# Routing and layer norms in pieces, weight copies step by step, a ring of seven, and one reciprocal for each head

### What does this kernel compute?

```python
qkv = x @ W_attn + b_attn                       # x (8, 512, 128)
att = einsum('bhqd,bhkd->bhqk', q, k) / sqrt(8) # 16 heads, causal
probs = softmax(att)
fire = sigmoid(st * (probs - thr))
mod = probs * (fire + lk * (1 - fire))
mod = mod / (sum(mod) + 1e-8)
x = layernorm(x + (mod @ v) @ W_proj + b_proj)
h = x @ W_in + b_in
probs = softmax(h @ W_gate + b_gate)            # 8 experts, the best 2
route = best two of probs, divided by their sum
mid = relu(h @ W1[e] + b1[e])                   # 128 -> 512
eout = mid @ W2[e] + b2[e]                      # 512 -> 128
x = layernorm(x + (sum of route * eout) @ W_out + b_out)
```

### Which lines change?

Seven things change together. Every head gets one reciprocal of four sums, at its fourth step, and GpSimd makes the four divisions in a row from there. The statistics and the application of both layer norms, the choice of experts and the giving of places are split into pieces in successive steps, with wider lags between the parts of a batch's end. The copies of expert weights, the load of `w2s` and the two clearings of scratch are issued at single steps instead of all ahead of step 0. The ring of expert weights has seven slots for four. The counts of places are copied out of PSUM, so that the bank comes free first. Expert tiles, scatters and gathers have other steps, above all in the tail.

```diff
-WRING = 4
+WRING = 7
-YT_TURN, PROJ, LN1_AT, POW1_AT, LN1B_AT, T1T, HROW, HT, GATE, POS = 77, 79, 80, 81, 83, 84, 86, 88, 92, 96
-SLOTS_AT, SCATTER_AT, T1B_AT = 97, 101, 116
+YT_TURN, PROJ, STATS1_AT, POW1_AT, LN1B_AT, T1T, HROW, HT, GATE = 77, 79, 81, 83, 85, 88, 90, 92, 94
+CHOOSE_AT, POS, PLACES_AT = 95, 102, 103
+SLOTS_AT, SCATTER_AT, T1B_AT = 108, 110, 116
+W2S_AT, W_ROWS_AT, W_ROWS_EVERY, CLEAR_AT = 20, 34, 6, (26, 84)
-MOE_FIRST = [136, 296, 424, 520, 555]
-MOE_EVERY = [8, 5, 4, 1.5, 1]
-SCATTER_EVERY = [4, 4, 4, 2, 0.25]
-GATHER_EVERY = [4, 4, 4, 2, 2, 1, 1, 0.5]
+MOE_FIRST = [145, 305, 433, 519, 569]
+MOE_EVERY = [8, 5, 3.7, 1.5, 1]
+SCATTER_EVERY = [4, 4, 4, 1.2, 0.25]
+GATHER_EVERY = [4, 4, 4, 2, 2, 0.5, 0.5, 0.5]
+TAIL_AMONG = 13
+for i in range(TILES[NS - 2]):
+    U[TILE0[NS - 2] + i] = 519 + 3 * i if i < TAIL_AMONG else 519 + 2 * TAIL_AMONG + i
-ZT_LAG, OUT_LAG, LN2_LAG, POW2_LAG, LN2B_LAG = 2, 4, 5, 6, 8
+ZT_LAG, OUT_LAG, STATS2_LAG, POW2_LAG, LN2B_LAG = [[wide if Z_AT[b] < B * STEPS else close for b in range(B)]
+                                                   for wide, close in ((4, 2), (6, 4), (8, 6), (10, 7), (12, 8))]
...
-            sp.dma_start(w2s[:, :, :], w2.rearrange("e (c p) d -> p (e c) d", p=P)).then_inc(s_big, 16)
-            sp.dma_start(w_dram[:, :, W_UP:W_DOWN], w1).then_inc(s_wrow, 16)
...
+                if s == W2S_AT:
+                    sp.dma_start(w2s[:, :, :], w2.rearrange("e (c p) d -> p (e c) d", p=P)).then_inc(s_big, 16)
...
+                e, r = divmod(s - W_ROWS_AT, W_ROWS_EVERY)
+                if r == 1 and 0 <= e < E:
+                    sp.dma_start(w_dram[e, :, W_UP:W_DOWN], w1[e]).then_inc(s_wrow, 16)
+                    sp.dma_start(w_dram[e, :, W_DOWN:W_NB].rearrange("p (c d) -> p c d", d=C),
+                                 w2[e].rearrange("(c p) d -> p c d", p=P)).then_inc(s_wrow, 16)
+                if s in CLEAR_AT:
+                    sp.dma_start(x_dram[CLEAR_AT.index(s)].rearrange("(n p) c -> p n c", p=P),
+                                 osb[:, 0:1, :].to_broadcast([P, MOST, C])).then_inc(s_clear, 16)
...
-                pool.wait_ge(s_rden, 2 * h + i // 2 + 1)
+                pool.wait_ge(s_rden, h + 1)
...
-                if sub == 0 and 0 < h <= B * H:
-                    normalise(h - 1, 2)
-                    normalise(h - 1, 3)
-                if sub == 2 and h < B * H:
-                    normalise(h, 0)
-                    normalise(h, 1)
+                if sub == 3 and h < B * H:
+                    for i in range(NT):
+                        normalise(h, i)
...
-            def reciprocal_den(h, half):
-                dve.wait_ge(s_exp, NT * h + 2 * half + 2)
-                cols = slice(2 * half, 2 * half + 2)
-                v.reciprocal(rden[:, h % ERING, cols], den[:, h % ERING, cols]).then_inc(s_rden, 1)
+            def reciprocal_den(h):
+                dve.wait_ge(s_exp, NT * (h + 1))
+                v.reciprocal(rden[:, h % ERING, :], den[:, h % ERING, :]).then_inc(s_rden, 1)
...
+                for part in range(1, 7):
+                    b = batch_at(s, CHOOSE_AT + part)
+                    if b is not None:
+                        choose_experts(b, part)
+                for part in range(1, 6):
+                    b = batch_at(s, PLACES_AT + part)
+                    if b is not None and b == SETS[SET_OF[b]][-1]:
+                        give_places(SET_OF[b], part)
...
-                if sub == 2 and h < B * H:
-                    reciprocal_den(h, 0)
-                if sub == 0 and 0 < h <= B * H:
-                    reciprocal_den(h - 1, 1)
+                if sub == 3 and h < B * H:
+                    reciprocal_den(h)
```

More of the change, by code:

```diff
@@ L91 @@
         free = GATHER[b] + int(2 * NT * GATHER_EVERY[b])
-Z_AT = {b: GATHER[b] + int(2 * NT * GATHER_EVERY[b]) + 2 for b in range(B)}
-ZT_LAG, OUT_LAG, LN2_LAG, POW2_LAG, LN2B_LAG = 2, 4, 5, 6, 8
+Z_AT = {}
+for b in range(B):
+    Z_AT[b] = max(GATHER[b] + int(2 * NT * GATHER_EVERY[b]) + 2, Z_AT[b - 1] + 6 if b else 0)
+ZT_LAG, OUT_LAG, STATS2_LAG, POW2_LAG, LN2B_LAG = [[wide if Z_AT[b] < B * STEPS else close for b in range(B)]
+                                                   for wide, close in ((4, 2), (6, 4), (8, 6), (10, 7), (12, 8))]
 SCATTERED_AT = [STEPS * bs[-1] + SCATTER_AT + int(2 * NT * len(bs) * SCATTER_EVERY[g]) for g, bs in enumerate(SETS)]
-END = Z_AT[B - 1] + LN2B_LAG + 2
+END = Z_AT[B - 1] + LN2B_LAG[B - 1] + 3
 def misc_table():
@@ L109, in misc_table @@
                      (at + VPROJ, 2, "v", b + 1)]
-        uses += [(Z_AT[b] + ZT_LAG, 6, "zT", b), (Z_AT[b] + OUT_LAG, 6, "out", b)]
+        uses += [(Z_AT[b] + ZT_LAG[b], 6, "zT", b), (Z_AT[b] + OUT_LAG[b], 6, "out", b)]
     for g, bs in enumerate(SETS):
@@ L264, in build @@
         picked = sb("picked", [P, 2 * NT + 1, E], BF16)
+        counts = sb("counts", [P, 2 * NT + 1, E])
         past = sb("past", [P, E, NT * 2])
@@ L430, in load_expert @@
                 if k == 0:
-                    sp.wait_ge(s_wrow, 16 * (E + 3))
+                    sp.wait_ge(s_wrow, 16 * (2 * E + 2))
                 if k >= WRING:
@@ L498, in _ @@
                         load_stack(b, 1)
+                if s == W2S_AT:
+                    sp.dma_start(w2s[:, :, :], w2.rearrange("e (c p) d -> p (e c) d", p=P)).then_inc(s_big, 16)
+                if s == W_ROWS_AT:
+                    sp.wait_ge(s_vc, 2)
+                    sp.dma_start(w_dram[:, :, W_NB:W_C2].rearrange("e p c -> p e c"),
+                                 nb1[:, :].rearrange("p (e c) -> p e c", c=NC)).then_inc(s_wrow, 16)
+                e, r = divmod(s - W_ROWS_AT, W_ROWS_EVERY)
[6 more added lines that the diff above has]
+                                 osb[:, 0:1, :].to_broadcast([P, MOST, C])).then_inc(s_clear, 16)
                 if s == C2_AT + 2:
@@ L513, in _ @@
                 for b in range(B):
-                    if s == Z_AT[b] + LN2B_LAG + 1:
-                        sp.wait_ge(s_ln2, b + 1)
+                    if s == Z_AT[b] + LN2B_LAG[b] + 2:
+                        sp.wait_ge(s_ln2, NT * (b + 1))
                         sp.dma_start(out_t[b], osb[:, :, :]).then_inc(s_out, 16)
@@ L613, in _ @@
                 if b is not None:
-                    pool.wait_ge(s_ln1, b + 1)
+                    pool.wait_ge(s_ln1, NT * (b + 1))
                     if b >= TBRING:
@@ L662, in _ @@
                             .then_inc(s_z, 1)
-                    if s == Z_AT[b] + POW2_LAG:
+                    if s == Z_AT[b] + POW2_LAG[b]:
                         pool.wait_ge(s_var[1], b + 1)
@@ L755, in _ @@
                             .then_inc(misc_emptied, 1)
-                b = batch_at(s, GATE + 1)
+                b = batch_at(s, CHOOSE_AT + 1)
                 if b is not None:
@@ L849, in link @@
                 dve.wait_ge(s_chain, links[0])
[L851 to L859, removed]
@@ L861, in layernorm_apply, with chained, chain, layernorm_stats @@
-            def layernorm_apply(dst, which, b, done):
+            def chained():
+                dve.wait_ge(s_chain, links[0])
+            def chain(ins):
+                links[0] += 1
+                ins.then_inc(s_chain, 1)
+            def layernorm_stats(which, part):
+                if part == 0:
+                    v.memset(ve[which][:, :], 0.0)
+                    for n in range(NT):
+                        ins = v.bn_stats(bn[which][:, n, :], res[which][:, n, :])
+                    chain(ins)
+                if part == 1:
+                    chained()
+                    for n in range(NT):
+                        ins = v.bn_aggr(mv[which][:, n, :], bn[which][:, n, :])
+                    link(ins)
+                    v.tensor_scalar(ve[which][:, :], mv[which][:, :, 1], LN_EPS, None, ALU.add).then_inc(s_var[which], 1)
@@ L862, in layernorm_apply @@
+            def layernorm_apply(dst, which, b, done, part):
                 dve.wait_ge(s_rstd[which], b + 1)
[L863 to L866, removed]
+                for n in (2 * part, 2 * part + 1):
+                    v.scalar_tensor_tensor(dst[:, n, :], res[which][:, n, :], mv[which][:, n, 0:1],
+                                           rstd[which][:, n:n + 1].to_broadcast([P, C]), ALU.subtract, ALU.mult)\
+                        .then_inc(done, 1)
@@ L868, in flat @@
             def flat(t):
                 return t.rearrange("p n c -> p (n c)")
[L871 to L901, removed]
@@ L903, in give_places @@
-            def give_places(m):
-                n = NT * len(SETS[m])
[L906 to L912, removed]
-                                     edges[:, 0:n].unsqueeze(1).to_broadcast([P, E, n]), ALU.is_gt))
-                link(v.tensor_reduce(ntile[:, :], past[:, :, 0:n], AX.X, ALU.add))
-                link(v.tensor_tensor(tprod[:, :, :], ntile[:, :].unsqueeze(1).to_broadcast([P, E, E]),
-                                     upto_e[:, :, :], ALU.mult))
```

(135 more changed lines are left out.)

### What did one profiled run look like?

How to read it: one execution, slowest core, us unless ns; L and a number is a source line. 1 busy time by engine, 2 the same in 40 slices (tenths; PEclk the granted TensorE clock), 3 DMA queues, 4 the chain that set the end, 5 groups by cost and what they waited for, 6 DMA issues and landing times.

```text
span 994.5 us, 18447 instructions
## 1 busy us (share of the span) xinstructions
PE 710.4 (71%) x5689; PEld 561.5 (56%) x5753; DVE 687.2 (69%) x1936; ACT 614.6 (62%) x1584; POOL 600.0 (60%) x814
## 2 busy tenths in 40 slices
PE   3538766777788767666887788869777886866642
PEld 1325554455666646454676676747665765766542
DVE  2645888778788878675887888878788882454222
ACT  3747876987788678766887588778675671100000
POOL 4636564875566458886654488578774693462614
PEclk9979977999899989786999799899998997999895
DMA  2991201422233214211444344425443355877631
GB/s 74 232 219 48 54 27 32 140 69 76 83 96 119 74 46 128 77 50 37 131 144 121 83 146 141 129 78 179 123 141 108 107 155 152 263 239 223 194 126 35
DMA packets 86064, 116.83 MB, mean 117 GB/s; under 512 B 10403, under 2 KB 66126, under 8 KB 85966
## 3 DMA queue, kind: packets, MB, share of 16 engines
q1 hardware_dynamic: 81870, 107.26, 37.5%
q0 software_dynamic: 4096, 8.40, 2.8%
HBM read 92.99 MB, written 26.82 MB: 120 GB/s over the span
## 4 chain that ended last, share of the span: by engine, by line
PE 23%; DVE 23%; issue 17%; POOL 14%; ACT 11%; SPq 5%; DMA 5%; POOLq 0%; ACTq 0%; DVEq 0%; PEldq 0%
DVE modt L826 6%; POOL ering L571 6%; DVE nmax L999 5%; ACT ering L773 4%; PE misc L1073 4%; PE tbank L1060 4%; POOL og L647 3%; ACT tring L721 3%; PE upbank L1114 3%; PE misc L1021 3%; PE upbank L1106 3%; POOL x_scratch L631 2%; DVE mid L976 2%; PE sbank L1129 2%; DVE t L864 2%
## 5 line engine op out<-in xcount | busy, mean ns | idle before, releaser
L571 POOL TENSOR_TENSOR ering<-ering,rden 128x512 f32<-128x512 f32 (+3 forms) x512 | 356.5, 720 | 245.5 <-DVE rden L814 243.9
L773 ACT ACTIVATE ering<-sbank,nmax 128x512 f32<-128x512 f32 (+3 forms) x512 | 269.9, 531 | 97.6 <-DVE nmax L999 93.1
L721 ACT ACTIVATE tring<-tbank,hb,hs 128x512 f32<-128x512 f32 (+1 forms) x384 | 264.4, 714 | 61.1 <-PE tbank L1060 58.2
L826 DVE SCALAR_TENSOR_TENSOR modt<-tring,ha,tbank 128x512 f32<-128x512 f32 (+1 forms) x384 | 249.9, 651 | 73.6 <-ACT tring L721 72.8
L999 DVE TENSOR_REDUCE nmax<-sbank 128x1 f32<-128x512 f32 (+3 forms) x512 | 236.6, 483 | 65.5 <-PE sbank L1131 64.1
L1060 PE MATMUL tbank<-ident,ering 128*128 128x128 f32 x1280 | 221.3, 294 | 59.5 <-POOL ering L571 44.2
L1060 PEld LDWEIGHTS tbank<-ident,ering 128*128 128x128 f32 x1280 | 152.1, 151 | 94.2 <-POOL ering L571 54.5
L1129 PE MATMUL sbank<-kstack,qstack 128*128 128x256 bf16 (+3 forms) x448 | 120.5, 313 | 38.5 <-DMA kstack<-k_scratch 24.5
L773 ACT ACTIVATION_READ_ACCUMULATOR ering<-sbank,nmax 128x1 f32 x512 | 106.4, 208 | 0.0
L1131 PE MATMUL sbank<-causal,identb 128*128 128x128 bf16 x512 | 103.0, 233 | 4.3 <-issue 0.9
L1106 PE MATMUL upbank<-xgT,wr 128*128 128x128 f32 x592 | 84.9, 289 | 19.2 <-DMA wr<-w_scratch 11.8
(11 more groups left out here) (158 smaller groups left out, 850.9 us busy)
## 6 DMA issues: line engine op xcount, KB each, us to landing
wr<-w_scratch SPq DMA_DIRECT2D x99, 578.0 KB, 4.0
qstack<-q_scratch SPq DMA_DIRECT2D x192, 32.0 KB
xg<-x_scratch SPq DMA_DIRECT2D x21, 256.0 KB, 3.2
o_scratch<-osl SPq DMA_DIRECT2D x21, 256.0 KB, 4.7
q_scratch<-qpart SPq DMA_DIRECT2D x24, 128.0 KB, 3.0
k_scratch<-kpart SPq DMA_DIRECT2D x24, 128.0 KB, 2.6
kstack<-k_scratch SPq DMA_DIRECT2D x32, 96.0 KB
x_scratch<-osb SPq DMA_DIRECT2D x2, 1472.0 KB, 11.7
```

Source lines behind the costliest of these rows:

```text
L571: g.tensor_tensor(e, e, rden[:, h % ERING, i:i + 1].to_broadcast([P, w]), ALU.mult).then_inc(s_prob, 1)
L721: a.activation(tring[:, n % TRING, 0:w], tbank[:, c, 0:w], ACT.Tanh, bias=hb[:, h % H:h % H + 1], scale=hs[:, h % H:h % H + 1]).then_inc(s ...
L773: a.activation(ering[:, h % ERING, P_OFF[q]:P_OFF[q] + w], sbank[:, Q_BANK[i], Q_COL[i]:Q_COL[i] + w], ACT.Exp, bias=nmax[:, h % ERING, i: ...
L826: v.scalar_tensor_tensor(modt[:, mod_place(h), CHUNK_OFF[c]:CHUNK_OFF[c] + w], tring[:, n % TRING, 0:w], ha[:, h % H:h % H + 1], tbank[:, ...
```

### What were the times without the change?

| what | before |
|---|---|
| median of 3 runs | 997.99 us |
| the profiled execution, its span | 996.27 us, 994.5 us |
| granted TensorE clock, mean | 0.903 |
| busy: TensorE matmul, VectorE | 710.4 us (71%), 687.2 us (69%) |
| busy: ScalarE, GpSimd | 614.6 us (62%), 600.0 us (60%) |
| GpSimd divisions (L571), 512 | 356.5 us, mean 720 ns, idle before them 245.5 us |
| TensorE transposes (L1060), idle before them | 59.5 us, 44.2 us of it until GpSimd's L571 |
| busy tenths of TensorE in 40 slices | 3538766777788767666887788869777886866642 |
| DMA in 40 slices | 2991201422233214211444344425443355877631 |

### Did it help?

New time over old: 1.036, so slower.

The kernel after takes 1033.91 us (median, 1033.08 to 1034.9) beside 999.75 us before: 1.036 times as long, 95% interval 1.0325 to 1.0394. The profiled execution's span is 1031.8 us against 994.5 us.

What follows compares the result with a forecast made beforehand. Attention, until about 820 us, was taken as paced by a loop through TensorE, VectorE, ScalarE and GpSimd, none saturated, then the expert tail. Sum: 998 - 12 - 35 - 10 + 28 = 969 us; range 930 to 1012 us.

Steps and rivals of the forecast that it cites:

- batch ends yield 35 us: VectorE's waits around second layer norms: wider lags, routing and first norm in pieces save about 15 plus 8 times 2.5 us.
- The merged reciprocal, charged 28 us: Every attention head: the single reciprocal waits for the last exponential, divisions begin late; costs 0.2 to 0.25 us per head.
- The start, 12 us: Start: copies and clearing issued step by step leave the key stacks' transfer alone, saving 12 of TensorE's 24.5 us wait.
- The tail, 10 us: Expert tail: three more weight slots and earlier routing of the last batch save 10 us of TensorE's weight waits.
- The rival named: Late divisions stretch every head 0.5 us, 64 us total; batch ends yield 15: about 1025 us. Chance of slower: 0.18.

### Why was the prediction wrong?

**The outcome.** The change was forecast to save 29 us and cost 36 by the ratio, 1.036 times before. Two causes make it slower. The first is the merged reciprocal with the four divisions in a row: put into the kernel before alone it costs 39 us, and taken out of the kernel after it gives 21 us. The second is the steps at which batches end and expert tiles stand. With the merge taken out, the kernel is still 1.0145 times before; moving just the tiles of the first three sets three steps later makes it 0.9794. So of the 36 us, 21 go when the merge is taken out; moving the tiles as well removes the other 14 and gives 21 more. The merge's price depends on what else is there, so the prices do not simply add.

**The failed step: batch ends yield 35 us.** The prediction took VectorE's waits of 4.31 and 3.76 us at one second norm, and an estimate of 2.5 us for each batch, as saved by wider lags and pieces. The runs show a loss with the new steps: without the merge the stretch from the second batch to the last head takes 722.1 us against 691.6 before, 30 us more. It failed because it priced only what the lags take away. It did not ask which work the later steps would meet on an engine that works in order. Without the merge TensorE stands there 17.9 us in wait for tokens, against 5.5 us before and 4.7 us with the tiles three steps later, where the stretch takes 700.1 us. With the pieces and the second norm's wide lags kept, and the rest of the batch's end and the tiles moved back 1 to 5 steps, it takes 689.6 us, 2 us under before: pieces and lags together do little good or harm there. The waits that were read are no measure of the time either. The 3.76 us for a projection are 0.0 at the same norm without the merge, and 4.57 us in the kernel with the earlier steps, which is the fastest; and before the change the other two second norms inside attention had no such wait. Which of the things that change with the tiles' steps costs most stays open.

**The merged reciprocal, charged 28 us.** Of its two mechanisms the first held: a reciprocal right behind the last maximum must wait for that tile's exponential. The second, that TensorE would wait longer on divisions begun late, does not show at this step: its waits for them are 60.7 us with the merge and 67.2 us without it, and 47.6 and 44.2 us in the kernel before with it and without. The wait of the reciprocal is 1.01 us in a bare head, half of it absorbed, since the 0.48 us that VectorE had waited for tanh went; the head grew from 4.08 to 4.47 us. The charge of 0.2 to 0.25 us for a head was near the 21 us found within the change (0.16 us for each of 128 heads), but under the 39 us found alone (0.30 us). Neither of the two steps tried is good. With the reciprocal and the divisions one step later VectorE no longer waits for exponentials, and the kernel gains only 7 us, as TensorE's waits for divisions rise from 60.7 to 122.3 us. With two early reciprocals but all four divisions in that later row, the row costs 15 us beside two pairs of divisions.

**The start, 12 us.** Right: of 24.5 us in two waits for key stacks, 11.1 us in one are left, so 13.4 us went. No run moves the copies alone, but the kernel before with the merge alone, which leaves them ahead of step 0, still has two such waits, 21.1 us. Without the merge the second batch begins 13.2 us earlier than before; with it 7.5 us, as the first batch's 16 heads pay part back.

**The tail, 10 us.** TensorE's waits for weights are gone, 26.5 us on three banks, of which the prediction had read 19.7 on two. But only 4 us came of it: the tail, 183.3 us before, is 179.3 us after and 177.0 us without the merge. Other waits grew: TensorE's for the sums of gathered outputs from 18.0 to 26.5 us, and GpSimd waits 11.8 us in one piece for an output store, where 5.4 us was the longest before. With the tiles shifted the tail is 168.3 us. Whether the seven slots or the new steps took the waits away was not tried.

**The rival named.** The prediction's way to slower, every head stretched by 0.5 us and batch ends yielding 15 us, was worked out at 1025 us and was right that it gets slower, and nearly right in its time, but the time is luck: a bare head was stretched by 0.39 us, the average head by 0.16 to 0.30 us, and the batch ends took about 30 us rather than gave 15.

### What carries over to other kernels?

In a static schedule of in-order queues, moving an instruction is priced by what it must wait for at its new place and by what then stands behind it, not by its own time: two instructions of 0.15 us merged into one of 0.18 us cost 21 to 39 us over 128 heads. Before two half steps are merged, ask whether both inputs are ready at the earlier one's place; otherwise the first half's head start is lost. When lags are widened, list for each engine what else is at the new steps, and try the neighbouring steps first; moving three starts by three steps was worth 35 us here.

### What did the runs show of the hardware that was not expected?

A wait of TensorE can be paid again by its clock. In the stretch of 15 us behind the first tile, the kernel without the merge shows a mean granted clock of 0.77, and the same 32 matmuls of a product with v take 4.10 us where they take 2.36 us with the tiles of three sets three steps later. The windows answer of the kernel without the merge (stretch, its length, busy us of PE, PEld, DVE, ACT, POOL with instructions; granted clock, DMA share, GB/s):

```profile
225.00:240.00 15.00, 11.39 (x86) 7.38 (x85) 9.51 (x25) 8.78 (x23) 6.58 (x9) 0.77 0.13 39
```

and of the one with the later tiles:

```profile
225.00:240.00 15.00, 12.09 (x115) 9.21 (x114) 10.74 (x32) 11.61 (x31) 5.69 (x9) 1.00 0.17 49
```

Around the first of them the clock stood at its lower level, 1.2 for 2.4 GHz, in one stretch just ahead of the 15 us and in one inside them:

```profile
217.10:223.80 6.70, 5.92 (x28) 5.21 (x29) 3.38 (x11) 3.40 (x7) 0.97 (x2) 0.50 0.62 179
230.70:237.40 6.70, 6.02 (x36) 3.17 (x40) 4.29 (x12) 5.09 (x16) 2.75 (x4) 0.50 0.00 0
```

The first low stretch began in TensorE's idle time of 3.29 us for tokens, and the transposes of the tokens behind it took 1.11 us, 0.66 us in the other kernel. The second, which the product with v met, began in an idle time of 1.07 us for VectorE, shortly behind one of 2.20 us for divisions. The Trainium skill, "TensorE: Matmul & The Clock Gate", section "What's actually happening", says that a gate passes fewer pulses when the engine has lately been little busy; the rows agree. Over the whole stretch from the second batch to the last head the mean granted clock is 0.91 in both kernels, so over that stretch the clock is not what sets them apart.

A transfer of tokens is longer than a bare step: it took 2.5 us at least and 3.5 us in the median from issue to landing in the kernel without the merge, a bare step about 1 us (4.08 us for the four of a head). The Trainium skill, "SBUF — State Buffer", section "The DMA setup-cost knee", gives about 2 us that every transfer costs whatever its size; the minimum of 2.5 us agrees.
